# A graph network whose layers project each row before they sum it, with a last layer that normalises on ScalarE

**Profiler page.** One profiled execution on the slowest core, in us unless ns is written; L12 is line 12 of the kernel. 1 busy time (PEld: TensorE's weight loads), 2 busy tenths in 40 slices (PEclk: granted clock), 3 DMA queues, 4 the chain that ended last, 5 costly groups with the idle time before them and its releaser, 6 DMA issues. The chain is left out here.

```text
span 5660.4 us, 153854 instructions
## 1 busy us (share of the span) xinstructions
PE 4941.6 (87%) x30148; PEld 3923.9 (69%) x30148; DVE 4554.1 (80%) x13641; ACT 3036.3 (54%) x10957; POOL 3182.6 (56%) x5235
## 2 busy tenths in 40 slices
PE   5999977760069998999989999999999999799999
PEld 2444432220058887888878888888888888599999
DVE  5999986659966665666679999999999999577777
ACT  3777753330034444444458887778777777333333
POOL 3666658874466665666657776667666766200000
PEclk9999989995589999999999999999999999799999
DMA  0000002219966665767744444444444444288888
GB/s 26 0 0 0 0 18 59 60 45 326 332 207 204 202 204 175 206 203 203 204 152 155 154 154 139 142 138 152 138 138 138 144 139 138 85 285 287 285 286 270
DMA packets 787874, 875.93 MB, mean 155 GB/s; under 512 B 102664, under 2 KB 655649, under 8 KB 787828
## 3 DMA queue, kind: packets, MB, share of 16 engines
q1 hardware_dynamic: 679908, 747.01, 41.6%
q0 software_dynamic: 56304, 77.18, 5.5%
q10 hardware_dynamic: 51616, 51.26, 2.6%
HBM read 592.86 MB, written 358.90 MB: 168 GB/s over the span
## 5 line engine op out<-in xcount | busy, mean ns | idle before, releaser
L1248 POOL DMA_INDIRECT others<-features,row x1173 | 1213.4, 1034 | 775.9 <-POOL row L1238 483.7
L1486 ACT ACTIVATE ex<-lg,nmx 128x64 f32<-128x64 f32 x3128 | 1039.2, 336 | 1.4 <-DVE nmx L1412 1.4
L1278 PE MATMUL ps_sum<-ident,scaled_own 128*128 128x128 f32 x2346 | 656.9, 280 | 378.7 <-DVE scaled_own L1163 361.6
L1282 PE MATMUL ps_sum<-pick,others 128*128 128x128 f32 x4692 | 857.0, 278 | 10.7 <-DMA others<-features,row 10.7
L1356 DVE SCALAR_TENSOR_TENSOR z<-ps_out,dinv,gb_sb 128x256 f32<-128x256 f32 x1173 | 564.6, 481 | 369.9 <-PE ps_out L1297 360.0
L1297 PE MATMUL ps_out<-gw_sb,sumT_all 128*128 128x256 f32 x3128 | 806.3, 380 | 0.0
L1282 PEld LDWEIGHTS ps_sum<-pick,others 128*128 128x128 f32 x4692 | 722.4, 194 | 35.6 <-DMA others<-features,row 11.6
L1469 ACT ACTIVATE y<-z,cinv 128x256 f32<-128x256 f32 x782 | 397.3, 508 | 649.3 <-DVE z L1356 643.1
L1322 PE MATMUL ps_tok<-xn,w 128*128 128x256 f32 x3128 | 739.3, 379 | 1.5 <-DVE w L1426 1.5
L1278 PEld LDWEIGHTS ps_sum<-ident,scaled_own 128*128 128x128 f32 x2346 | 333.0, 142 | 510.6 <-DVE scaled_own L1163 449.2
L1322 PEld LDWEIGHTS ps_tok<-xn,w 128*128 128x128 f32 x3128 | 591.4, 190 | 95.9 <-DVE w L1426 2.3
(11 more groups left out here) (266 smaller groups left out, 12709.5 us busy)
## 6 DMA issues: line engine op xcount, KB each, us to landing
own<-features SPq DMA_DIRECT2D x1173, 128.0 KB
features<-y SPq DMA_DIRECT2D x782, 128.0 KB
slice_weights<-w SPq DMA_DIRECT2D x391, 256.0 KB, 2.1
o_w<-slice_weights SPq DMA_DIRECT2D x195, 512.0 KB
x_rows<-y SPq DMA_DIRECT2D x391, 128.0 KB
xres<-in_x SPq DMA_DIRECT2D x390, 128.0 KB
o_x<-x_rows SPq DMA_DIRECT2D x195, 256.0 KB
out<-o_o SPq DMA_DIRECT2D x195, 256.0 KB
```

Of the source, the lines that this page charges most:

```text
L1248: nc.gpsimd.indirect_dma_start(out=others[b][:], out_offset=None, in_=source[0:NT * P, :], in_offset=bass.IndirectOffsetOnAxis(ap=row[:, r ...
L1278: nc.tensor.matmul(ps_sum[b][:, part], scaled_own[:, q, part], ident[:], is_transpose=True, start=True, stop=False)
L1282: last = nc.tensor.matmul(ps_sum[b][:, part], others[o][:, part], pick[:, q, :], start=False, stop=True)
L1486: nc.scalar.activation(ex[:, b, part], lg[:, b, part], ACT.Exp, bias=nmx[:, b, h:h + 1], accum_out=tot[:, b, h:h + 1]).then_inc(exp_done, 1)
```

**Timings so far.**

| | us |
|---|---|
| time, median of 3 (lowest, highest) | 5668.38 (5663.70, 5672.41) |
| time of the profiled execution | 5662.2 |
| its span | 5660.4 |
| PE busy | 4941.6 (87%) |
| VectorE busy | 4554.1 (80%) |
| ACT busy | 3036.3 (54%) |
| GpSimd busy | 3182.6 (56%) |
| each of the first two layers: stretch, PE busy | 650, 624 |
| last layer, VectorE, mean of one: xn (normalisation), lg (logits plus bias), sumT_low (a split), rtot | 0.696, 0.679, 0.420, 0.170 |

**Task.**

```python
def _gcn_conv(x, W, b, row, col, val, n):
    h = x @ W
    msg = val[:, None] * h[col]
    out = jax.ops.segment_sum(msg, row, num_segments=n)
    return out + b
...
for W, b in ((W0, b0), (W1, b1), (W2, b2)):
    val = _gcn_norm(row, col, n)
    x = jax.nn.relu(_gcn_conv(x, W, b, row, col, val, n))
...
slice_weights = jax.nn.softmax((x_mid @ W_slice + b_slice) / temp, axis=-1)
slice_norm = slice_weights.sum(axis=2)
slice_token = jnp.einsum('bhnc,bhng->bhgc', fx_mid, slice_weights)
...
x = x + _L0_gnn_ref(_layernorm(x, axis=-1), ..., edge_index)
x = x + _L0_ffn_ref(_layernorm(x, axis=-1)[None], ...)[0]
```

**Modification.** The weights are applied before the sum over neighbours. The pass over the input now normalises, projects by the first layer's weights and scales by cinv (project_first); its stores are issued by ACT. Each of the first two layers (graph_layer) sums projected rows with dinv in the picks and in the own rows' scale, adds the bias and applies relu on ACT in the turned layout, and projects by the weights of the next layer; its sums run two tiles ahead of its projections. The last layer (last_layer) has no projection: it sums rows untransposed, with the bias from a matmul, and VectorE adds the own rows. Its normalisation moves to ACT, with the shift of the mean made by a small VectorE operation, and the logits' bias comes from a matmul, so that maximum and exponentials read PSUM. The one-hot of the picks is built by an operation with two tensor inputs. The token sums are laid out as features by slices, which the stage slices reads without transposes. The orders and offsets of the last layer's steps are new on all engines.

```diff
+                                                    ident[:, P // 2:P // 2 + 1].to_broadcast([P, P]), ALU.add))
+                    for parts, whole, n in ((gb_parts, gb_sb, D), (blog_parts, blog, INNER)):
+                        ch.link(nc.vector.tensor_copy(high_part[:, 0:n], whole[:]))
+                        ch.link(nc.vector.tensor_copy(parts[0:P // 2, :], high_part[0:P // 2, 0:n]))
+                        ch.link(nc.vector.tensor_tensor(parts[half, :], whole[half, :], high_part[half, 0:n],
+                                                        ALU.subtract))
...
                     V.tensor_tensor(cinv[:], raised[:], mask[:], ALU.mult).then_inc(masked, 1)
                     dve.wait_ge(masked, 2)
+                    ch.link(V.tensor_tensor(own_scale[:], selfs[:], dinv[:], ALU.mult))
+                    ch.link(V.tensor_tensor(scratch[:], dinv[:], slot_dinv[:], ALU.subtract))
...
-def layer_norm_pass(nc, x, to, NT, LAST, D, minus_half, eps, cinv, sb, sem):
...
+def project_first(nc, x, to, k, sb, ps, sem):
...
+                def turn(t, p):
+                    pe.wait_ge(xn_done, t.n + 1)
+                    if t.reused(1):
+                        pe.wait_ge(turned_copied, t.plus(-1).n * PAIRS + (p + 1))
+                    for j in range(in_pair(t, p)):
+                        for f in range(FC):
+                            part = slice(f * P, (f + 1) * P)
+                            last = nc.tensor.transpose(ps_T[p][:, j, part], xn[:, t.slot(B), 2 * p + j, part],
+                                                       k["ident"][:])
...
+                def project(t, p):
+                    pe.wait_ge(turned_copied, t.n * PAIRS + (p + 1))
+                    if t.reused(1):
+                        pe.wait_ge(y_done, t.plus(-1).n * PAIRS + (p + 1))
+                    for j in range(in_pair(t, p)):
+                        for f in range(FC):
+                            last = nc.tensor.matmul(ps_out[p][:, j, :], xnT[:, p, j, f * P:(f + 1) * P],
+                                                    k["w"][:, f, :], start=(f == 0), stop=(f == FC - 1))
+                    last.then_inc(outs_done, 1)
+                for t in steps(pe, -1, NG, B, end=NG, ahead=1):
+                    for p in range(PAIRS):
+                        at(t, 1, lambda u: turn(u, p))
+                        at(t, 0, lambda u: project(u, p))
...
+                def copy_turned(t, p):
+                    act.wait_ge(turned, t.n * PAIRS + (p + 1))
+                    if t.reused(1):
+                        act.wait_ge(outs_done, t.plus(-1).n * PAIRS + (p + 1))
+                    m = in_pair(t, p)
+                    nc.scalar.activation(xnT[:, p, 0:m, :], ps_T[p][:, 0:m, :], ACT.Copy).then_inc(turned_copied, 1)
...
+                def scale_out(t, p):
                     b = t.slot(B)
...
+                    act.wait_ge(outs_done, t.n * PAIRS + (p + 1))
+                    if t.reused(B):
+                        act.wait_ge(y_out[b], t.uses(B) * 16)
+                    for j in range(in_pair(t, p)):
+                        n = t.n * T + (2 * p + j)
+                        last = nc.scalar.activation(y[:, b, 2 * p + j, :], ps_out[p][:, j, :], ACT.Copy,
+                                                    scale=cinv[:, bass.ds(n, 1)])
+                    last.then_inc(y_done, 1)
...
+                def store(t):
+                    b = t.slot(B)
+                    act.wait_ge(y_done, t.n * PAIRS + PAIRS)
                     if t.g is not None or t.at < NG - 1:
...
+                for t in steps(act, -1, NG + 1, B, end=NG, behind=1, ahead=1):
+                    for p in range(PAIRS):
+                        if p == 1:
+                            at(t, -1, store)
+                        at(t, 1, lambda u: copy_turned(u, p))
+                        at(t, 0, lambda u: scale_out(u, p))
...
-def layer(nc, l, fused, k, sb, ps, sem):
...
+def graph_layer(nc, l, k, sb, ps, sem):
...
+            @block.tensor
+            def _(pe):
+                def aggregate(t):
+                    q, o = t.slot(B), t.slot(G)
+                    pe.wait_ge(own_scaled, t.n + 1)
+                    pe.wait_ge(picks, t.n + 1)
+                    if t.reused(B):
+                        pe.wait_ge(relu_done, t.plus(1 - B).n)
+                    for f in range(FC):
+                        part = slice(f * P, (f + 1) * P)
+                        nc.tensor.matmul(ps_sum[q][:, part], scaled_own[:, q, part], ident[:], is_transpose=True,
+                                         start=True, stop=False)
+                        if f == 0:
+                            pe.wait_ge(others_in[o], t.uses(G) * 16 + 16)
+                        last = nc.tensor.matmul(ps_sum[q][:, part], others[o][:, part], pick[:, q, :],
+                                                start=False, stop=True)
+                    last.then_inc(sums, 1)
+                def project(t):
+                    b, q = t.slot(2), t.slot(B)
+                    pe.wait_ge(relu_done, t.n + 1)
+                    if t.reused(2):
+                        pe.wait_ge(y_done, t.plus(-1).n)
+                    for f in range(FC):
+                        last = nc.tensor.matmul(ps_out[b], hT[:, q, f * P:(f + 1) * P], k["w"][:, f, :],
+                                                start=(f == 0), stop=(f == FC - 1))
+                    last.then_inc(outs_done, 1)
+                for t in steps(pe, -2, NT, G, end=NT, ahead=2, buffers=G):
+                    at(t, 2, aggregate)
+                    at(t, 0, project)
...
+                def scale_out(t):
+                    b, q = t.slot(2), t.slot(B)
+                    dve.wait_ge(outs_done, t.n + 1)
+                    if t.reused(B):
+                        dve.wait_ge(y_out[q], t.uses(B) * 16)
+                    V.tensor_scalar(y[:, q, :], ps_out[b], k["cinv"][:, bass.ds(t.n, 1)], None,
+                                    ALU.mult).then_inc(y_done, 1)
+                for t in steps(dve, -3, NT, B, end=NT, ahead=3):
+                    at(t, 3, pick_others)
+                    at(t, 3, scale_own)
+                    at(t, 0, scale_out)
...
+            @block.scalar
+            def _(act):
+                def relu(t):
+                    q = t.slot(B)
+                    act.wait_ge(sums, t.n + 1)
+                    if t.reused(B):
+                        act.wait_ge(outs_done, t.plus(1 - B).n)
+                    for f in range(FC):
+                        part = slice(f * P, (f + 1) * P)
+                        last = nc.scalar.activation(hT[:, q, part], ps_sum[q][:, part], ACT.Relu,
+                                                    bias=k["bT"][:, f:f + 1])
+                    last.then_inc(relu_done, 1)
+                for t in steps(act, 0, NT, B):
+                    relu(t)
...
+def last_layer(nc, k, sb, ps, sem):
...
                 def aggregate(t):
...
+                    if t.reused(2):
+                        pe.wait_ge(z_done, t.plus(-1).n)
+                    nc.tensor.matmul(ps_sum[b], k["bias_pick"][:], k["gb_parts"][:], start=True, stop=False)
                     pe.wait_ge(picks, t.n + 1)
+                    pe.wait_ge(others_in[o], t.uses(G) * 16 + 16)
+                    nc.tensor.matmul(ps_sum[b], pick[:, q, :], others[o][:], start=False, stop=True).then_inc(sums, 1)
...
+                def logits(t):
                     b = t.slot(2)
...
                     if t.reused(2):
...
+                        pe.wait_ge(exp_done, t.plus(-1).n * H)
+                    nc.tensor.matmul(ps_log[b], k["bias_pick"][:], k["blog_parts"][:], start=True, stop=False)
+                    pe.wait_ge(turned_rest, t.n + 1)
                     for f in range(FC):
...
+                def tokens(t):
+                    n, q = t.rows(LAST), t.slot(B)
+                    first, final = t.g is None and t.at == 0, t.g is None and t.at == NT - 1
+                    pe.wait_ge(w_done, t.n + 1)
                     for f in range(FC):
...
+                for t in steps(pe, -4, NT + 1, G, end=NT, behind=1, ahead=4, buffers=G):
+                    at(t, 1, turn)
+                    at(t, 4, aggregate)
+                    at(t, -1, tokens)
+                    at(t, 1, logits)
...
+                    V.scalar_tensor_tensor(pick[:, b, :], iota[:, :P], k["slot_node"][:, bass.ds(t.n, 1)],
+                                           k["slot_dinv"][:, bass.ds(t.n, 1)].to_broadcast([P, P]), ALU.is_equal,
+                                           ALU.mult).then_inc(picks, 1)
+                def add_own(t):
+                    b, q = t.slot(2), t.slot(B)
+                    dve.wait_ge(own_in[q], t.uses(B) * 16 + 16)
+                    dve.wait_ge(sums, t.n + 1)
+                    V.scalar_tensor_tensor(z[:, b, :], own[:, q, :], k["own_scale"][:, bass.ds(t.n, 1)], ps_sum[b],
+                                           ALU.mult, ALU.add).then_inc(z_done, 1)
...
```

(154 more changed lines are left out.)

422 lines of the change are left out of this document (199 added, 223 removed).

**Forecast.** TensorE was to bound the first pass and graph layers, a loop without overlap the last layer. From 5668 us: +140 first pass, -40 graph layers, +100 last layer, -5 slices, giving 5863 us, range 5700 to 6010.

**After the run.** New time over old: 1.1125, so slower.

The changed kernel took 6305.07 us (median of 4, 6299.32 to 6309.08) beside 5666.46 us before: a ratio of 1.1125, 95% interval 1.1105 to 1.1144. It is 639 us slower. The direction was forecast, the size was not: the forecast was 5863 us, at most 6010.

A forecast was written before the change was run, and what follows sets the result against it.

The forecast's parts named there:

- The last layer: Last layer: less VectorE work, but a new order closing a loop, 5.3 us a tile, 2072 us for 391 tiles: +100 us.
- The loop itself: Last layer: w, maximum, low part, shift, normalisation, eight exponentials, rtot, none overlapping: 5.4 us, or 5.3 with neighbours' overlap.
- The first pass: Pass over the input: TensorE now projects every tile and becomes the limit, 1.15 us a tile, 465 us in all: +140 us.
- The graph layers: First two layers: TensorE work stays, sums two tiles ahead close only small gaps: -20 us each, -40.
- The other side: Last layer: exponentials from PSUM every 0.25 us, loop 4.5 us, layer 210 us shorter, whole about 5550 us; faster 0.16.

**Why the direction was right and the size wrong.**

**The last layer, the step that failed.** The forecast was that the new order of steps closes a loop in the last layer: the division (w) of one tile, then maximum, low part (of the split product that gives the logits) and shift of the mean on VectorE, normalisation and eight exponentials on ACT, reciprocal, and the next w, with no overlap. It was priced at 5.3 us a tile from durations of the kernel before, for +100 us. The loop is there, but the tile took 6.34 us from one w to the next and the layer 519 us more. The term that was mis-sized is w and the shift: they were entered at 0.68 and 0.17 us and took 1.47 and 0.63 us. Against their lengths without the stall that is (1.475 - 0.692) + (0.632 - 0.150) = 1.27 us a tile, or 495 us for 391 tiles. It is all of the difference to the tile without stalls, 5.07 us.

**The main cause.** While GpSimd adds a tile's weights to their sum (1.28 us), w and the shift on VectorE, whose inputs all lie in SBUF, do not finish; a shift that takes 0.14 us alone took 1.59 us and ended 0.03 us after the add. These operations lie on the loop, so the wait is paid in full. Two runs show it. With the add made one column wide (the slice sums then lack the other 511) the kernel took 5801 us for 6305. With the whole add kept, but GpSimd's turn held back until the shift is made, it took 5800.38 us, a ratio of 1.0268 (1.0248 to 1.0288) to the 5646 us of the kernel before beside it. So about 500 of the 639 us (505 by the medians, 498 by the length of the last layer) are the place in time where the add falls, not the work itself. In that second run the add stalled the one-hot of the picks instead (1.21 us for 0.34), in time in which VectorE would otherwise wait for the exponentials, and that cost nothing. TensorE's granted clock, 0.91 in the last layer of the changed kernel and 1.00 in both of these runs, does not explain the loss: the maximum waited 2.2 of 500 us for the logits.

**Why the durations of before did not warn enough.** In the old order GpSimd's add of a tile waited for w and started behind its end, so it never met w: all 391 took 0.679 to 0.715 us. It met the normalisation on VectorE, which took 1.36 us in 22 of 80 cases, each time begun 0.05 us behind the add, and 0.41 us in the others. Its group in the last layer of the kernel before (3500 to 4000 us), then a case of each sort with its add:

```profile
L1385 DVE TENSOR_SCALAR xn<-y,mv,rstd 128x256 f32<-128x256 f32 x99 | 68.9, 696 | 16.1 <-POOL rstd L1224 16.1
```

```profile
3604.10 0.41 DVE L1385 TENSOR_SCALAR xn<-y,mv,rstd 128x256 f32<-128x256 f32 x1
...
3609.20 1.36 DVE L1385 TENSOR_SCALAR xn<-y,mv,rstd 128x256 f32<-128x256 f32 x1 [0.47 <-POOL rstd L1224]
```

```profile
3604.26 1.38 POOL L1231 TENSOR_TENSOR weight_sum<-weight_sum,w 128x512 f32<-128x512 f32 x1 [0.31 <-DVE w L1426]
...
3609.15 1.26 POOL L1231 TENSOR_TENSOR weight_sum<-weight_sum,w 128x512 f32<-128x512 f32 x1
```

The same kind of operation takes 0.401 us in the first pass, so the mean of 0.696 us was a warning that this layer has a stall in it. In the new order w comes in the same turn as its exponentials, while GpSimd is still busy with the gather and then the add of the tile before, and they collide in 28 of 64 tiles.

The Trainium skill, SBUF — State Buffer, section Who interferes with whom, says that a VectorE instruction with two SBUF inputs contends with a GpSimd instruction that reads SBUF, while one with at most one SBUF input, outside the two-port modes, does not. The traces agree for w, shift and pick, which have two (up to 2.60, 1.59 and 1.34 us beside the add; in the run with the normalisation on VectorE pick took up to 2.13), and for maximum, low part and z, which have at most one and read PSUM (0.68, 0.41 and 0.47 us, as ever). The normalisation on VectorE, with one tensor and two numbers a partition, was held too (1.36 us before, 2.31 us when moved back, 0.41 alone); no run here shows whether it ran in such a mode. The same page says that the order of issue decides who blocks. By the recorded starts, w had begun 0.63 to 0.74 us ahead of the add and still waited for its end, so the recorded start of an operation did not tell who came first.

**The loop itself.** That the order closes a loop was right, and it was somewhat overpriced: without stalls it is 5.07 us (forecast 5.3 to 5.4), since exponentials from PSUM start every 0.29 us instead of 0.33. It is the reason why the last layer did not gain from three operations less on VectorE. With the add one column wide, VectorE was busy 3.5, ACT 3.3 and TensorE 4.4 us of 5.07. With the normalisation moved back to VectorE as well, so that the exponentials no longer stand behind it, the tile fell to 4.13 us with TensorE full, and the kernel took 5440 us. Against the old kernel's layer the loop alone costs about 20 us (2010 us with the one-column add, 1988 before), where +100 was forecast; against the same kernel with the normalisation on VectorE it costs about 360 us (5801 and 5440 us, with the kernel before at 5646 and 5678 us beside them). So without the stalls the change would still have been slower, by 2.7%, and mostly through the first pass.

**The first pass.** The forecast of +140 us, with TensorE as the new limit at 1.15 us a tile, came out at +127: 448 us, TensorE busy 400.00 of 400 us in the middle, DMA share down from 0.97 to 0.73. It takes 1.08 us a tile where 1.15 was entered. The projection of the last layer is what went away for it, and in that layer nothing was gained.

**The graph layers.** Forecast -40, measured -21 us for the two, from waits of TensorE that became shorter with the sums two tiles ahead (busy 624 of 650 us a layer before, 620 of 634 and 621 of 638 after). The limit stays TensorE's work, which is the same.

**The other side.** The way to a faster kernel that was named, exponentials every 0.25 us and a loop of 4.5 us, did not come: they start every 0.29 us, no run shows 0.25, and the normalisation alone takes 0.60 us on ACT where 0.50 was entered.

**What stays open.** The last stage took 15 us more (741 for 726) with the same code and counts. It took 737 to 741 us in every variant of the changed kernel, also in those without stalls in the last layer, so the stalls are not the reason, and what is stays open. Moving only VectorE's division back one turn gave 7347 us. TensorE's list now has the tokens ahead of the logits, and the maximum waited 279 of 500 us for the logits; TensorE's granted clock was down to 0.84 as well, and how the 1042 us share out between the two is not shown. The old order as a whole, with the new operations, wasn't tried.

**What to carry to other kernels.**

A duration of a row holds for the neighbours it had. Before you move a VectorE operation whose inputs all lie in SBUF, look at what GpSimd runs at that time; if the operation is on a loop, a long GpSimd operation is to fall where VectorE waits anyway, and a wait and a new order in GpSimd's list can place it there (505 us here). A mean far above what the same operation takes elsewhere can hide two sorts of cases: look at them one by one. When several engines run lists of steps over the same tiles, follow the loop through all lists: a VectorE order undone without TensorE's cost 1042 us.

**What the runs showed of the hardware that was not expected.**

- w started up to 0.74 us ahead of the recorded start of GpSimd's add, longer than it takes alone (0.69), stood until the add's end and then took 0.55 us more: by these times it had done almost nothing before. Where the add started 0.89 us or more behind, w was over by then and had taken 0.69 us.
- A gather issued by GpSimd (1.06 us) that ran over the whole of a w, with the w begun 0.20 us behind its start, did not lengthen it (0.69 us); GpSimd's add did.
- The stall goes the other way too: in the kernel before, GpSimd's small rstd took 1.11 us where w had begun 0.01 us ahead of it, and 0.57 us where w began 0.12 us behind.
- Eight exponentials with an accumulator started every 0.29 us when they read PSUM, every 0.33 us when they read SBUF.
